# Gate's rank products moved behind up's main products, in a fused four-layer low-rank kernel

## The diff under test

Gate's function now issues only the main products. The rank products are a function of their own, called twice behind up's main products: first gate's pair, which signals `s_g`, then up's pair, which signals `s_u`. The wait for `bl` (`v_bl`) moves with them.

```diff
-            def gate_or_up(which, bank, s, h, done):
+            def gate_or_up(which, bank, s, h):
                 for c in range(KC):
                     three(ps[:, bank], wgu_hi[:, s, which, c], wgu_lo[:, s, which, c],
                           y_hi[:, c, half(h)], y_lo[:, c, half(h)], c == 0, False)
+
+            def rank_part(which, bank, s, h, done):
                 pe.wait_ge((a_tg, v_tu)[which], h + 1)
                 tt = tg if which == 0 else tu
                 for p in range(2):
...
                 n = 2 * q + s
                 pe.wait_ge(a_wg, n + 1)
                 pe.wait_ge(v_wg, n + 1)
-                pe.wait_ge(v_bl, n + 1)
                 if not first:
                     pe.wait_ge(a_silu, n)
-                gate_or_up(0, GATE, s, h, s_g)
+                gate_or_up(0, GATE, s, h)
 
             def up(q, s, h, first=False):
                 if not first:
                     pe.wait_ge(v_act, 2 * q + s)
-                gate_or_up(1, UP, s, h, s_u)
+                gate_or_up(1, UP, s, h)
+                pe.wait_ge(v_bl, 2 * q + s + 1)
+                rank_part(0, GATE, s, h, s_g)
+                rank_part(1, UP, s, h, s_u)
```

## The program it belongs to

```python
def _L2_cond_ref(x, W_gate, W_up, W_down, A_gate, B_gate, A_up, B_up, A_down, B_down, lora_indices, layer_idx):
    B, N, H, F = (4, 64, 512, 1376)
    SCALE = 0.5
    def lora_add(base, inp, A, B):
        Ab = A[layer_idx][lora_indices]
        Bb = B[layer_idx][lora_indices]
        t = jnp.einsum('bri,bni->bnr', Ab, inp)
        return base + jnp.einsum('bor,bnr->bno', Bb, t) * SCALE
    gate = lora_add(jnp.einsum('bnh,fh->bnf', x, W_gate), x, A_gate, B_gate)
    up = lora_add(jnp.einsum('bnh,fh->bnf', x, W_up), x, A_up, B_up)
    act = jax.nn.silu(gate) * up
    down = lora_add(jnp.einsum('bnf,hf->bnh', act, W_down), act, A_down, B_down)
    return down
...
x = x + _L2_cond_ref(x, ...)
x = x + _L3_cond_ref(x, L3_cond_A, L3_cond_B, itok_B_3_7)
```

## The kernel as it stood

| | before |
|---|---|
| median of 3 runs | 292.02 us (291.48 to 292.2) |
| profiled execution, its time and span | 292.09 us, span 290.3 us |
| TensorE matmul busy | 283.9 us, 98% |
| VectorE busy | 176.6 us, 61% |
| ScalarE busy | 132.7 us, 46% |
| TensorE's share of the chain that ended last | 91% |
| idle of TensorE put down to the silu | 0.4 us, once |
| granted TensorE clock | 0.999 |

### Profiler output for the unedited kernel

How to read it: one execution, slowest core, us unless ns; L and a number is a source line. 1 busy time by engine, 2 the same in 40 slices (tenths; PEclk the granted TensorE clock), 3 DMA queues, 4 the chain that set the end, 5 groups by cost and what they waited for, 6 DMA issues and landing times.

```text
span 290.3 us, 4900 instructions
## 1 busy us (share of the span) xinstructions
PE 283.9 (98%) x1551; PEld 232.5 (80%) x1551; DVE 176.6 (61%) x298; ACT 132.7 (46%) x236; POOL 48.9 (17%) x64
## 2 busy tenths in 40 slices
PE   8999999999999999999999999999999999999993
PEld 3698888887878888888888888888788888888882
DVE  5899999969985733445533463956285563341344
ACT  2789887426674342244342254443144434222232
POOL 0201000049995000000000000000599000000000
PEclk9999999999999999999999999999999999999999
DMA  6965232224414444233244331032666424400003
GB/s 157 399 226 186 82 104 70 81 65 105 152 54 154 136 148 139 97 128 120 99 144 145 107 121 65 10 122 75 178 188 225 146 76 147 181 0 3 0 2 145
DMA packets 22220, 34.69 MB, mean 120 GB/s; under 512 B 3700, under 2 KB 12020, under 8 KB 22196
## 3 DMA queue, kind: packets, MB, share of 16 engines
q1 hardware_dynamic: 21092, 34.04, 36.2%
q10 hardware_dynamic: 1104, 0.35, 0.5%
HBM read 32.29 MB, written 2.10 MB: 118 GB/s over the span
## 4 chain that ended last, share of the span: by engine, by line
PE 91%; DVE 5%; ACT 2%; issue 0%; DVEq 0%; ACTq 0%
PE ps L367 25%; PE ps L368 25%; PE ps L369 24%; PE ps L512 3%; PE ps L395 3%; PE ps L378 2%; PE ps L573 2%; PE ps L539 2%; DVE y_lo L942 1%; PE ps L385 1%; DVE bl L1147 1%; DVE y L1173 1%; DVE wgu_lo L942 1%; ACT y_hi L694 1%; PE ps L564 1%; PE ps L448 1%
## 5 line engine op out<-in xcount | busy, mean ns | idle before, releaser
L367 PE MATMUL ps<-y_hi,wgu_hi 128*128 128x512 f32 x176 | 69.0, 392 | 0.5 <-ACT silu_g L854 0.4
L368 PE MATMUL ps<-y_lo,wgu_hi 128*128 128x512 f32 x176 | 68.8, 391 | 0.0
L369 PE MATMUL ps<-y_hi,wgu_lo 128*128 128x512 f32 x176 | 68.5, 389 | 0.0
L367 PEld LDWEIGHTS ps<-y_hi,wgu_hi 128*128 128x128 f32 x176 | 33.0, 188 | 7.4 <-issue 1.1
L369 PEld LDWEIGHTS ps<-y_hi,wgu_lo 128*128 128x128 f32 x176 | 33.0, 188 | 7.0
L368 PEld LDWEIGHTS ps<-y_lo,wgu_hi 128*128 128x128 f32 x176 | 33.1, 188 | 6.0
L367 PE MATMUL ps<-act_hi,wd_hi 128*128 128x512 f32 x88 | 34.7, 394 | 0.0
L368 PE MATMUL ps<-act_lo,wd_hi 128*128 128x512 f32 x88 | 34.5, 392 | 0.0
L369 PE MATMUL ps<-act_hi,wd_lo 128*128 128x512 f32 x88 | 34.3, 389 | 0.0
L942 DVE TENSOR_TENSOR wgu_lo<-wgu,wgu_hi 128x1024 fp32r<-128x1024 f32 x22 | 29.3, 1333 | 5.1 <-ACT wgu_hi L694 5.1
L854 ACT ACTIVATE silu_g<-ps 128x512 f32<-128x512 f32 x22 | 13.1, 595 | 39.9 <-PE ps L512 39.8
(11 more groups left out here) (173 smaller groups left out, 485.6 us busy)
## 6 DMA issues: line engine op xcount, KB each, us to landing
wgu<-wgu_dram SPq DMA_DIRECT2D x22, 512.0 KB, 3.3
blr<-bgu_dram SPq DMA_DIRECT2D x88, 64.0 KB
wd<-wd_dram SPq DMA_DIRECT2D x22, 256.0 KB, 3.8
y<-x_dram SPq DMA_DIRECT2D x4, 512.0 KB, 8.1
out_dram<-y SPq DMA_DIRECT2D x7, 256.0 KB, 3.3
w<-w_dram SPq DMA_DIRECT2D x2, 512.0 KB, 8.2
w_room<-w_dram SPq DMA_DIRECT2D x2, 512.0 KB, 10.0
bdr<-bd_dram SPq DMA_DIRECT2D x8, 128.0 KB
```

What stands on the lines that cost most here:

```text
L367: nc.tensor.matmul(out, w_hi, r_hi, start=start, stop=False, skip_group_check=True)
L368: nc.tensor.matmul(out, w_hi, r_lo, start=False, stop=False, skip_group_check=True)
L369: return nc.tensor.matmul(out, w_lo, r_hi, start=False, stop=stop, skip_group_check=True)
```

## A guess before measuring

The prediction took TensorE to bound the kernel where the change acts, its matmuls following without a gap. Stalls of 0.7 and 2.5 us, 3.2 us in sum, added to 292.0 us gave about 295.2 us, between 293.9 and 296.2.

## On the chip

Slower: a run takes 0.89% more time than it did.

The changed kernel takes 294.28 us (median of 7), beside 292.02 us for the kernel before (median of 7): a ratio of 1.0089, 95% interval 1.0073 to 1.0104, or 2.6 us more (2.1 to 3.0); the two medians lie 2.3 us apart. The profiled execution took 294.4 us with a span of 292.6 us, 2.3 us longer than before.

What follows compares the result with a forecast made beforehand.

Steps and rivals of the forecast that it cites:

- Most chunks cost nothing: In most chunks the later silu costs nothing, as down's twelve products ahead of the next gate hide silu and product.
- Stall in chunk 2: Second half, chunk 2: `out_three(0, 1)` behind up waits for the addition that frees SPARE, about 2.5 us of stall.
- Stall behind chunk 0 of the second half: Gate of chunk 1 follows up at once and writes the bank the silu reads: about 0.7 us of stall.
- third stall in the first half: First half, where the silu already ends last: a possible stall that would add to the sum, given no size.
- The sum, 3.2 us: On TensorE the two second-half stalls add, 0.7 + 2.5 = 3.2 us, with nothing later to absorb it.
- the rival: TensorE has unseen slack at both places, or gains from rank products standing together: stays at 292.0 us; within 0.3% 0.06.

## Looking back

### Why the prediction was right, and where its sum missed

**The change makes the kernel slower, by 2.6 us (ratio 1.0089, 1.0073 to 1.0104), and the main cause is one wait.** In chunk 2 of the second half TensorE's product behind up (the second of the fourth layer's four results) needs a PSUM bank that a VectorE addition frees. That addition stands behind VectorE's making of the low part of `wd`, down's weights, this behind ScalarE's cast of `wd`, and this, in the third chunk of each half alone, behind the silu. With gate's rank products moved behind up the silu starts one block of matmuls later, and the whole chain of 2.4 us comes into the open: TensorE stands 2.45 us longer there. With only the cast of `wd` put ahead of the silu, and everything else of the change left in, the kernel took 292.08 us beside 291.96 (ratio 1.0006, 0.9991 to 1.0022).

**Most chunks cost nothing: right.** The prediction held that the twelve products of down hide the later silu. The distance from one chunk to the next did not grow, 8.66 us instead of 8.68. With the old order in chunks 0 and 2 of the second half and the new one in the other 20, the ratio was 0.9983 (0.9968 to 0.9999); a cost in every chunk would have shown there as a slowdown.

**Stall in chunk 2, predicted 2.5 us for the wait on the addition: measured 2.45.** From up's rank products to the product that waits, 0.24 us became 2.69. The figure came from the distance from the silu's start to the addition's end, 2.43 us, read in the trace of before where it was hidden, and from the order of each engine's instructions. Its steps did not change when the chain moved: 198.56 to 201.00 is 2.44 us.

**Stall behind chunk 0 of the second half, where gate of the next chunk waits for the silu, predicted 0.7 us: measured 0.70 in the trace** (0.24 us became 0.94). Its three terms, the silu's start, its 0.60 us and 0.14 for the release, came out as taken. The times bear it out more loosely. With the cast of `wd` put first the kernel took 292.08 us, and 291.50 with the old order in chunks 0 and 2 instead: 0.6 us apart, of 0.80 gained at this stall and its restart and 0.30 lost again at a later wait. With the old order put back in chunk 0 alone the kernel took 294.97 us, no less than the changed kernel. In four of its six executions the mean granted clock was 0.993 or 0.994, and the profiled one of these shows the clock at half for some 3.4 us behind the stall of chunk 2.

**No third stall in the first half: right.** There the silu's table load of 1.28 us begins before the wait for gate, and the silu ends 1.89 us behind the load's start, where it was 1.90; TensorE's idle time there is 0.46 us and was 0.44.

**The sum, 3.2 us "with nothing later to absorb it": this is the step that missed.** The two stalls are 3.15 us, but something later did absorb a part. In the kernel before, the weights `wd` of chunk 3 of the second half land late, the cast of them and the silu behind it are late, and gate of chunk 4 waits: 9.02 us from chunk 3 to chunk 4 where a plain chunk takes 8.68. The list of TensorE's waits doesn't show it, as the idle time is hidden under the modelled end of a matmul. The changed kernel reaches this place 2.8 us later, with the data at the same time, and takes 8.66 us: 0.34 us absorbed. Two terms more were put at nothing. About 0.4 us are gained in the chunks, since up's twelve main products take 2.75 us right behind a rank pair and 2.72 behind gate's main products; the prediction named such gains only as the rival that would bring the whole kernel back to 292.0 us. And TensorE restarts about 0.1 us slower behind each stall, 0.2 in all. With them the sum is 2.6 us, in the middle of the measured 2.1 to 3.0. The range, 293.9 to 296.2 us, held the median of 294.28, near its lower end; three of the seven executions, at 293.5 to 293.6, lie below it.

**What stays open.** Why main products run some 5 ns slower for the first few behind short ones is not shown; only that they do, in both traces. The gain was taken from starts in the traces, and no timed run shows it by itself: the kernel with the old order in chunks 0 and 2 was 0.5 us faster than before (0.0 to 0.9), but in its trace the wait for the late `wd` had grown by 0.45 us, as much as the gain. That `wd` causes this wait is read from the traces; no run moved its load.

### What to carry to other kernels

In this kernel moving a signal later on the saturated engine was free wherever other work of that engine covered the consumer. So walk through the places where the sequence breaks its pattern, the first chunks and those with inserted work, and follow there, in each engine's order, what stands behind the delayed instruction even if it doesn't depend on it. Here a weight cast with its data long there was held up by a silu. To take a chain's price, measure it from start to end where it is still hidden: it kept its length when exposed. Then look behind the new stall for a wait on something that does not move with it, here a DMA: that wait shrinks by as much as the engine comes later. Such a wait can be missing from a list of idle times, and shows as one chunk that takes longer than its neighbours from start to start.

### What the runs showed of the hardware

A stall of 2.3 us on TensorE can cost more than itself. Behind a stall of this length the granted clock stayed at 1.00 in the changed kernel's profiled execution and came back at 0.50 for about 3.4 us in that of a near copy, which cost another 1.6 us. Among the timed executions of the changed kernel one of seven had a mean clock of 0.992 and took 295.62 us, the others, at 0.999 or 1.0, 293.5 to 294.4. Of the copy that differed only by the old order in chunk 0, four of six had 0.993 or 0.994; whether the shift of the stall in time made this more frequent is not settled by so few. In the two kernels without the stall of chunk 2 the mean clock was never under 0.997 in 24 executions. The Trainium skill, "TensorE: Matmul & The Clock Gate", Part 1, has 1.2 and 2.4 GHz as the two states that one sees; the profiled execution of the copy agrees, with 0.50 and 1.00 as the granted shares and values between only where a stretch holds both.

In both traces twelve matmuls of 512 columns took 2.75 us right behind a pair of 256 columns and 2.72 us elsewhere: here a pair of short matmuls cost about 0.03 us beyond its own length.
